# Attention scores of eight heads from 64-row operands spread through device memory, turned minima in all four graphs, and a new instruction order

## The edit

Queries and keys are projected once, with 128 columns each, into the two halves of one bank, and split into `qk_hi` and `qk_lo` by ScalarE and VectorE. The sync queue writes both parts twice to device memory, with four terms a feature (for the queries hi, lo, hi, lo; for the keys hi, hi, lo, lo), and reads them back so that a head lies on 64 rows; 1 MB is written and 1 MB read a graph, in rows of 1 KB. One matmul per head and half of the nodes then forms all four terms, 4 matmuls a pair. `FUSED` now holds all four graphs: the 32 exponentials of graphs 0 and 1 and VectorE's four copies of turned weights go, and two matmuls a head come to 16 heads. The result is written over the input tile. The lists of all engines are reordered: masks come early or late around the edges by distance, loads are issued in another order, and much else moves by a few places. The tail of TensorE's list is shown as the last piece.

```diff
-FUSED = range(2, BATCH)
+FUSED = range(BATCH)
 LAST = BATCH - 1
 DVE_KEEPS = tuple(() if a in FUSED else (3, 7) for a in range(BATCH))
...
-SPLIT_PARTS = [("conv1", D), ("wse", P), ("whh", 3 * D), ("wih", 6 * D), ("wq", HEADS * ROWS), ("wk", HEADS * ROWS)]
+SPLIT_PARTS = [("conv1", D), ("wse", P), ("whh", 3 * D), ("wih", 6 * D), ("wq", D), ("wk", D)]
...
-        q_round = sb("q_round", [P, 2, N], F32R)
-        q_minus = sb("q_minus", [P, 2, N], F32R)
-        k_hi = sb("k_hi", [P, 2, N], F32R)
-        k_lo = sb("k_lo", [P, 2, N], F32R)
+        qk_hi = sb("qk_hi", [P, 2, N], F32R)
+        qk_lo = sb("qk_lo", [P, 2, N], F32R)
+        q_rows = sb("q_rows", [P, PAIRS, N], F32R)
+        k_rows = sb("k_rows", [P, PAIRS, N], F32R)
+        q_spread = nc.dram_tensor("q_spread", (BATCH, P, TERMS, N), F32, kind="Internal").ap()
+        k_spread = nc.dram_tensor("k_spread", (BATCH, P, TERMS, N), F32, kind="Internal").ap()
...
+            def twice(part, c):
+                return part[:, c].bitcast(F32).rearrange("p (o n) -> p o n", o=1).broadcast_to([P, 2, N])
+
+            def load_spread_hi(a):
+
+                sp.wait_ge(ready["qk_hi"], a + 1)
+                sp.dma_start(q_spread[a, :, 0::2], twice(qk_hi, 0)).then_inc(spread["hi"], 16)
+                sp.dma_start(k_spread[a, :, 0:2], twice(qk_hi, 1)).then_inc(spread["hi"], 16)
+
+            def load_spread_lo(a):
+                sp.wait_ge(ready["qk_lo"], a + 1)
+                sp.dma_start(q_spread[a, :, 1::2], twice(qk_lo, 0)).then_inc(spread["lo"], 16)
+                sp.dma_start(k_spread[a, :, 2:4], twice(qk_lo, 1)).then_inc(spread["lo"], 16)
+
+            def load_heads(a, half):
+
+                sp.wait_ge(spread["hi"], 2 * 16 * (a + 1))
+                sp.wait_ge(spread["lo"], 2 * 16 * (a + 1))
+                if a > 0:
+                    sp.wait_ge(ready["score_p"], HEADS * (a - 1) + (half + 1) * HEADS // 2)
+                pairs = slice(half * PAIRS // 2, (half + 1) * PAIRS // 2)
+                for dst, src in ((q_rows, q_spread), (k_rows, k_spread)):
+                    by_pair = src[a].rearrange("(p r) j n -> (r j) p n", p=PAIRS)
+                    sp.dma_start(dst[:, pairs].bitcast(F32), by_pair[:, pairs]).then_inc(rows_ready[half], 16)
...
+            load_spread_hi(0)
+            load_spread_lo(0)
+            load_heads(0, 0)
+            load_heads(0, 1)
...
             batch_norm_roots()
+            masks(0)
             scaled_ident()
...
-            masks(0)
-            residual_conv(0)
+            near_edges(0)
             layer_norm(1, 1)
-            near_edges(0)
...
-            def round_keys(a):
-                act.wait_ge(ready["k_p"], a + 1)
-                act.activation(k_hi[:], score[1][:].rearrange("p (g n) -> p g n", g=2), ACT.Copy, scale=HD ** -0.5).then_inc(ready["k_hi"], 1)
-
-            def round_queries(a):
-                act.wait_ge(ready["q_p"], a + 1)
-                act.activation(q_round[:], node[:].rearrange("p (g n) -> p g n", g=2), ACT.Copy).then_inc(ready["q_round"], 1)
+            def round_heads(a):
+                act.wait_ge(ready["qk_p"], a + 1)
+                if a > 0:
+                    act.wait_ge(spread["hi"], 2 * 16 * a)
+                act.activation(qk_hi[:], node[:].rearrange("p (c n) -> p c n", c=2), ACT.Copy).then_inc(ready["qk_hi"], 1)
...
-            exponentials(0, 0)
...
-            def split_keys(a):
-                dve.wait_ge(ready["k_hi"], a + 1)
-                dve.scalar_tensor_tensor(out=k_lo[:], in0=score[1][:].rearrange("p (g n) -> p g n", g=2), scalar=HD ** -0.5,
-                                         in1=k_hi[:].bitcast(F32), op0=ALU.mult, op1=ALU.subtract).then_inc(ready["k_lo"], 1)
-
-            def split_queries(a):
-
-                dve.wait_ge(ready["q_round"], a + 1)
-                wait(dve, "score_p", HEADS * a)
-                dve.scalar_tensor_tensor(out=q_minus[:], in0=q_round[:].bitcast(F32), scalar=const("high_rows"),
-                                         in1=node[:].rearrange("p (g n) -> p g n", g=2), op0=ALU.mult, op1=ALU.subtract).then_inc(ready["q_minus"], 1)
+            def split_heads(a):
+                dve.wait_ge(ready["qk_hi"], a + 1)
+                if a > 0:
+                    dve.wait_ge(spread["lo"], 2 * 16 * a)
+                dve.tensor_tensor(qk_lo[:], node[:].rearrange("p (c n) -> p c n", c=2), qk_hi[:].bitcast(F32), ALU.subtract).then_inc(ready["qk_lo"], 1)
...
-            def project_heads(dst, w, name):
-                for g in range(2):
-                    last = product(dst[:, g * N:(g + 1) * N], w, g * P, (x3T_hi[:], x3T_lo[:]), start=g == 0, stop=g == 1)
-                last.then_inc(ready[name], 1)
-
-            def keys(a):
+            def heads(a):
 
                 if a == 0:
-                    pe.wait_ge(ready["het"], BATCH - 1)
-                    pe.wait_ge(ready["gate_tanh"], BATCH - 1)
-                    pe.wait_ge(ready["w_lo"], len(SPLIT_COLUMNS))
-                wait(pe, "shifted", T * HEADS * a)
+                    pe.wait_ge(ready["w_lo"], len(SPLIT_COLUMNS) + 1)
                 pe.wait_ge(ready["x3T_lo"], a + 1)
-                project_heads(score[1], "wk", "k_p")
-
-            def queries(a):
-                pe.wait_ge(ready["x3T_lo"], a + 1)
-                project_heads(node, "wq", "q_p")
+                for c, name in enumerate(("wq", "wk")):
+                    last = product(node[:, c * N:(c + 1) * N], name, 0, (x3T_hi[:], x3T_lo[:]), start=c == 0, stop=c == 1)
+                last.then_inc(ready["qk_p"], 1)
...
             def scores(a, pair):
 
-                if pair == 0:
-                    pe.wait_ge(ready["q_minus"], a + 1)
-                    pe.wait_ge(ready["k_lo"], a + 1)
+                if pair % (PAIRS // 2) == 0:
+                    half = 2 * pair // PAIRS
+                    pe.wait_ge(rows_ready[half], FILL * (a + 1))
                 both = (2 * pair, 2 * pair + 1)
                 seeded = (a, 2 * pair) not in EDGED
                 if seeded:
...
                 else:
                     wait(pe, "shifted", freed(a, pair))
                 for t in range(T):
-                    for k in (k_hi, k_lo):
-                        for h in both:
-                            rows, group = slice(ROWS * (h % GH), ROWS * (h % GH + 1)), h // GH
-                            last = pe.matmul(score_bank(a, h)[:, t * N:(t + 1) * N], q_minus[rows, group, t * P:(t + 1) * P], k[rows, group],
-                                             start=not seeded and k is k_hi, stop=k is k_lo, tile_position=(ROWS * (h % GH), 0),
-                                             skip_group_check=seeded)
-                            if t == T - 1 and k is k_lo:
-                                last.then_inc(ready["score_p"], 1)
+                    for h in both:
+                        first = 64 * (h % 2)
+                        rows = slice(first, first + TERMS * HD)
+                        last = pe.matmul(score_bank(a, h)[:, t * N:(t + 1) * N], q_rows[rows, pair, t * P:(t + 1) * P], k_rows[rows, pair],
+                                         start=not seeded, stop=True, tile_position=(first, 0), skip_group_check=seeded)
+                        if t == T - 1:
+                            last.then_inc(ready["score_p"], 1)
...
-            project(1)
+            turn_x3(3)
             turn_weights(2, 4)
+            heads(3)
             scores(2, 3)
             turn_weights(2, 5)
-            turn_x3(3)
+            turn_weights(2, 6)
             weigh(2, 0)
-            turn_weights(2, 6)
-            queries(3)
             turn_weights(2, 7)
-            keys(3)
             weigh(2, 1)
+            values(3)
+            turn_sums(2)
+            residual_last(0)
             scores(3, 0)
             scores(3, 1)
-            values(3)
+            turn_o(2)
             turn_weights(3, 0)
-            turn_sums(2)
             turn_weights(3, 1)
+            scores(3, 2)
```

More of the change, by code:

```diff
@@ L23 @@
 GH = P // ROWS
+PAIRS = HEADS // 2
+TERMS = 4
+FILL = 2 * 16
 TAPS = 17
@@ L50 @@
 SPLIT_EDGES = [0, START["wih"] - SPLIT_START, START["wq"] - SPLIT_START, SPLIT]
+Q_COLUMNS, K_COLUMNS = (slice(START[name] - SPLIT_START, START[name] - SPLIT_START + D) for name in ("wq", "wk"))
 SPLIT_COLUMNS = [slice(lo, hi) for lo, hi in zip(SPLIT_EDGES, SPLIT_EDGES[1:])]
@@ L232, in gnn_stack_kernel @@
         ready = {name: sem(f"{name}_ready") for name in products}
+        spread = {part: sem(f"spread_{part}") for part in ("hi", "lo")}
+        rows_ready = [sem(f"rows{half}_ready") for half in range(2)]
         split_loaded = [sem(f"split{k}_loaded") for k in range(len(SPLIT_COLUMNS))]
@@ L291, in _ @@
             load_x(1)
+            load_xT(3)
             load_adjT(1)
+            load_consts(LAYER_START, SPLIT_START, "layer_const")
+            load_x(2)
+            load_adjT(2)
+            load_adjT(3)
+            load_x(3)
+            load_split(0)
```

(241 more changed lines are left out.)

228 lines of the change are left out of this document (101 added, 127 removed).

## What the kernel has to compute

```python
q = (h @ W_q.T).reshape(b, n, H, HD).transpose(0, 2, 1, 3)
k = (h @ W_k.T).reshape(b, n, H, HD).transpose(0, 2, 1, 3)
v = (h @ W_v.T).reshape(b, n, H, HD).transpose(0, 2, 1, 3)
edge_bias = jnp.einsum('bij,h->bhij', edge, W_e[:, 0])
scores = jnp.einsum('bhid,bhjd->bhij', q, k) / math.sqrt(HD) + edge_bias
scores = jnp.where(adj_mask[:, None], scores, -jnp.inf)
attn = jax.nn.softmax(scores, axis=-1)
out = jnp.einsum('bhij,bhjd->bhid', attn, v)
return out.transpose(0, 2, 1, 3).reshape(b, n, D) @ W_o.T
```

## The kernel as it stood

| what | value |
|---|---|
| median of 3 runs | 146.78 us (146.77 to 147.49) |
| the profiled execution: its time, its span | 146.82 us, 144.9 us |
| busy in the span: TensorE matmul, weight load | 133.8 us (92%), 112.9 us (78%) |
| VectorE, ScalarE, GpSimd | 100.3 us (69%), 98.2 us (68%), 69.2 us (48%) |
| the chain that ended last: TensorE, GpSimd, ScalarE, VectorE, DMA, issue | 60%, 11%, 6%, 6%, 6%, 5% |

### Profiler output for the unedited kernel

The page is one execution under the profiler, slowest core; times in us unless marked ns, Lnnn a source line. Parts: engine busy times, 40 slices in busy tenths (PEclk is TensorE's granted clock), DMA queues, the critical chain, the costliest instruction groups (busy, mean ns, idle before and its releaser), DMA issues.

```text
span 144.9 us, 3281 instructions; the slowest of 8 cores (143.9 to 144.9 us)
## 1 busy us (share of the span) xinstructions
PE 133.8 (92%) x1102; PEld 112.9 (78%) x1102; DVE 100.3 (69%) x365; ACT 98.2 (68%) x229; POOL 69.2 (48%) x100
## 2 busy tenths in 40 slices
PE   6999788999899999999999999999999999899960
PEld 2475666899899987998997789999959987689530
DVE  6147567429579878989869188797785886397462
ACT  3448286992456668999996999997938755636520
POOL 2346785999304092130385902015760039998213
PEclk9999999999999999999999999999999999999998
DMA  4889997000000000000000000000010000000111
GB/s 109 160 232 274 328 297 264 14 0 0 7 0 0 0 0 5 0 0 2 5 0 0 7 0 0 0 5 2 0 36 5 0 0 0 0 5 2 41 36 36
DMA packets 4196, 6.78 MB, mean 47 GB/s; under 512 B 466, under 2 KB 2516, under 8 KB 4052
## 3 DMA queue, kind: packets, MB, share of 16 engines
q1 hardware_dynamic: 4180, 6.57, 15.5%
HBM read 6.05 MB, written 0.52 MB: 45 GB/s over the span
## 4 chain that ended last, share of the span: by engine, by line
PE 60%; POOL 11%; ACT 6%; DVE 6%; DMA 6%; issue 5%; SPq 4%; POOLq 0%; DVEq 0%; ACTq 0%
PE layer_bank_b L1382 11%; PE turn_bank L1522 8%; DMA adjT_in<-in_adjT 6%; PE att_bank L1549 5%; PE score_bank L1498 5%; POOL conv_lo L354 3%; SPq L251 3%; PE layer_bank_a L1413 3%; POOL mask L374 3%; PE node_bank L1337 2%; PE turn_bank L1528 2%; POOL nearT L391 2%; PE node_bank L1270 2%; PE node_bank L1344 1%; PE turn_bank L1312 1%
## 5 line engine op out<-in xcount | busy, mean ns | idle before, releaser
L319 POOL TENSOR_SCALAR var_eps<-moments 128x2 f32<-128x2 f32 x15 | 4.0, 270 | 51.3 <-DVE moments L897 51.0
L1058 DVE CUSTOM_DVE_ANT_0 weights<-score_bank,mask 128x256 f32<-128x256 f32 x44 | 16.2, 420 | 5.8 <-issue 4.1
L622 ACT ACTIVATE score_bank<-adj_in,minus_we 128x512 f32<-128x512 f32 x22 | 14.9, 692 | 4.3 <-DVE lowest L1058 4.3
L1522 PE MATMUL turn_bank<-consts,weights 128*128 128x128 f32 x112 | 17.1, 275 | 0.6 <-DVE lowest L1058 0.4
L630 ACT ACTIVATE weights<-weights,lowest 128x256 f32<-128x256 f32 x32 | 14.0, 508 | 0.9 <-DVE lowest L1058 0.9
L1522 PEld LDWEIGHTS turn_bank<-consts,weights 128*128 128x128 f32 x112 | 12.5, 140 | 2.1 <-issue 1.5
L366 POOL TENSOR_TENSOR edge<-edge,mask 128x512 f32<-128x512 f32 x10 | 11.7, 1168 | 0.8
L321 POOL TENSOR_TENSOR rstd<-var_eps,minus_half 128x2 f32<-128x2 f32 x15 | 11.0, 736 | 1.3
L639 ACT ACTIVATE weightsT<-turn_bank 128x512 f32<-128x512 f32 x12 | 7.2, 598 | 6.4 <-PE turn_bank L1528 6.2
L1382 PE MATMUL layer_bank_b<-c_lo,conv_hi 128*128 128x256 f32 x68 | 9.6, 288 | 0.0
L1277 PE MATMUL layer_bank_c<-idle 128*128 128x512 bf16 x27 | 8.3, 438 | 1.3 <-POOL idle L324 1.3
(11 more groups left out here) (266 smaller groups left out, 411.2 us busy)
## 6 DMA issues: line engine op xcount, KB each, us to landing
weightsT<-in_conv SPq DMA_DIRECT2D x1, 1088.0 KB, 12.7
adj_in<-in_adj SPq DMA_DIRECT2D x4, 256.0 KB, 6.6
adjT_in<-in_adjT SPq DMA_DIRECT2D x4, 256.0 KB, 8.5
xT_in<-in_xT SPq DMA_DIRECT2D x4, 128.0 KB, 5.7
x_in<-in_x SPq DMA_DIRECT2D x4, 128.0 KB, 9.7
consts<-in_packed SPq DMA_DIRECT2D x1, 512.0 KB, 8.7
consts<-in_packed SPq DMA_DIRECT2D x1, 384.0 KB, 10.1
out<-result SPq DMA_DIRECT2D x3, 128.0 KB, 1.7
```

The lines of the kernel that those rows point to most:

```text
L622: act.activation(score_bank(a, h)[:], adj_in[:, a].rearrange("p t m -> p (t m)"), ACT.Copy, scale=minus_we[:, h:h + 1]).then_inc(ready["se ...
L1058: dve.tensor_tensor_reduce(out=weights[:, h % GH, cols], in0=score_bank(a, h)[:, cols], in1=bias[:, cols], scale=1.0, scalar=HUGE, op0=ALU ...
L1522: last = pe.matmul(turn_bank(a, h)[:, k * N + t * P:k * N + (t + 1) * P], weights[:, h % GH, t * N + k * P:t * N + (k + 1) * P], const("id ...
```

## On the chip

Change in run time: +13.3%.

The changed kernel took 167.72 us, median of 3 runs (165.39 to 170.3), against 146.78 us. The ratio to the kernel before is 1.1332 with a 95% interval of 1.1283 to 1.1382; it leaves a disturbed run out, and by it the loss is 0.1332 x 146.78 = 19.6 us.

The account below looks back on a forecast made before the run. From about 40 us TensorE was taken as close to full, so its issue time was counted first; 146.8 - 1.5 (TensorE) - 1 (order) - 0.3 (ScalarE, VectorE) + 1.5 (exposed round trip) = 145.5 us, range 142.5 to 149.0 us.

Parts of the forecast that it names:

- The round trip takes 6 to 8 us with the splits, and 1 to 2 us of it are exposed, in the last graph alone.: Between `heads` and `scores`: write, read and splits take 6 to 8 us; other work covers all but 1 to 2 us.
- the strongest way to the slow side: Small packets make the round trip 9 to 10 us, TensorE stands 3 to 4 us in graph 3: 148.5 us; slower 0.28.
- the 5.5 us counted for it: Other work in TensorE's list between `heads` and `scores` in graph 3, some 5.5 us, to cover the round trip.
- A wait costs its length.: In the last graph, 1 to 2 us of exposed round trip were added to the time as 1.5 us.
- The new order gives 1 us.: Masks of 1.95 us each leave the way of the edges by distance near 32 and 51 us: 1 us less for both.
- TensorE is full, so 6.5 us fewer matmuls give 6.5 us.: On TensorE from about 40 us: 3.7 us less for scores over 16 pairs, 2.8 us less for projections.
- The price of a score matmul: On TensorE, a step of two heads' score matmuls takes 0.12 us; two steps fewer save a pair 0.23 us.
- The minima turned in graphs 0 and 1 cost 5.0 us of TensorE, and ScalarE's 14.0 us give only tenths back.: Subtracting minima for 16 more heads adds 5.0 us on TensorE; 14.0 us fewer ScalarE exponentials give some tenths of a microsecond.
- Products and minima together: On TensorE, cheaper scores and projections less the added minima matmuls: about 1.5 us less.

## Afterwards

### Why the prediction was wrong

The forecast was 145.5 us, faster; the kernel took 167.72 us, slower by a ratio of 1.1332. The main cause is the round trip of queries and keys through device memory: with all the changed arithmetic, the same order on the engines that compute and the same traffic, but with scores that need not wait for their own rows, the kernel took 154.07 us, some 12 us less than the 166.1 us of the changed kernel (the ratio times the 146.57 us that the kernel before took beside that run). In the old order the same wait weighs more: with the spread and the cheaper products alone the kernel took 184.18 us, and 145.53 us once the scores need not wait. The second cause is the new order: the same arithmetic without the wait took 147.98 us in the old order, so the new one costs 6.1 us. Along this path the steps are: cheaper products -1.0 us (146.57 to 145.53), turned minima +2.4 us (to 147.98), new order +6.1 us (to 154.07), round trip +12 us (to 166.1). Trip and order depend on each other: the new order costs 6.1 us where nothing waits for the trip, and where something does it leaves 8.7 us of waits on the slowest core, where the old order left 31.0 us.

- **The round trip takes 6 to 8 us with the splits, and 1 to 2 us of it are exposed, in the last graph alone.** This is the step that failed most. The mechanism was named, also as the strongest way to the slow side (9 to 10 us of trip, 148.5 us), but its size was wrong twice. The trip takes 11.3 us from the start of the rounding to the first score, 10.7 us from its end: a sync queue that needs 0.5 to 0.6 us for each issue, 3.3 us for the last write to land, 5.1 us for the first half of the rows. The estimate had been drawn from one store of 128 KB that landed in 1.7 us; here four writes and then four reads of 256 KB are in flight together. And all four graphs waited, 2.4, 0.9, 2.0 and 3.3 us (8.7 us in all on the slowest core), not only the last. In the last graph the cover was longer than the 5.5 us counted for it, 8.4 us in the kernel without the wait, or more would have been exposed. The Trainium skill, page "DMA: Bandwidth & Descriptors", section "Anatomy of one DMA", gives a fit for DMAs of the GpSimd path, about 2.0 us fixed plus bytes at 436 GB/s, and puts most of the fixed part down to the confirmation of the write; for 256 KB that makes an estimate of 2.6 us a hop. The medians measured here, on the sync queue, are above it, 2.7 to 3.4 us for the writes and 3.4 to 4.5 us for the reads.
- **A wait costs its length.** The forecast added 1.5 us for 1 to 2 us of exposed trip. Behind the waits of the first and last graph TensorE ran at a granted clock of 0.50 to 0.63, 1.2 GHz for the most part, and four transposes took 1.09 us instead of 0.60 us. With idle matmuls in the waits the ratio fell from 1.1332 to 1.1159, some 2.5 us; where they reached up to the scores the clock stayed at 1.00, and on a core of the same run where they ended 1.84 us short it fell to 0.50. The Trainium skill, page "TensorE: Matmul & The Clock Gate", section "HAM oscillation", describes a matmul kernel in which every wait for DMA brought TensorE back at half its clock. The waits of 2.43 and 3.33 us on the slowest core agree with that; those of 0.89 and 2.03 us do not, the clock behind them stayed at 1.00. Waits of 8.7 us and 2.5 us of clock leave about 1 us of the 12 us; the other engines, which stood idle with TensorE, start late behind it as well, but what that costs was not measured by itself.
- **The new order gives 1 us.** It costs 6.1 us. The forecast looked at masks moved out of the way near 32 and 51 us and not at what the order does to the end. Without the trip the last projection issues its last matmul at 125.4 us and the first score of the last graph starts at 133.75 us in the new order; with the same arithmetic in the old order these are 124.3 and 127.15 us. So the attention of the last graph starts 6.6 us later, and nothing behind it makes that up. The work between the two is no additional work: TensorE has issued some 30 matmuls fewer ahead of the projection than in the old order (865 against 897). Moving them behind it would have cost nothing if the projection had come earlier by as much; it came 1.1 us later, after 8.3 us of idle TensorE instead of 6.2 us. Which of the moved steps holds it back was not tested.
- **TensorE is full, so 6.5 us fewer matmuls give 6.5 us.** The price of a score matmul was right: a pair's scores went from 0.67 to 0.43 us. The gain was 1.0 us. TensorE showed 9.95 of 10 us busy, but its busy time overlaps pipelined matmuls, and it was not what paced the kernel alone: with the products cheaper its waits for the edges by distance grew from 0.7 to 2.4 us and GpSimd's share of the chain that ended last from 11% to 25%. More than a third of that share is the edges of the last graph, GpSimd's work from 118 to 132 us; TensorE reaches its last weighted sums only 0.2 us before what follows from them is ready, so by this trace a still faster TensorE would have waited there.
- **The minima turned in graphs 0 and 1 cost 5.0 us of TensorE, and ScalarE's 14.0 us give only tenths back.** The sign was right: 2.4 us in the old order, half the term. How much of the rest is a TensorE whose queue is worth less than its length, as for the products, and how much is ScalarE's saving, was not measured. Products and minima together were forecast at -1.5 us and measured at +1.4 us.

### What to carry to other kernels

A layout change through device memory is priced from the last write of the producer to the first use: each issue on the queue, the landing of the last write, the landing of the reads, at the size and number really in flight; and it is paid once for every tile whose cover is shorter. Cover is not free: work put between producer and consumer costs nothing only as far as the producer comes earlier by it, and where something else holds the producer back, the work is paid in the last tile. An engine that looks full gives back its saved time only if the next engine on the chain can also go faster: here, with busy shares of two more engines near 90%, 1.0 of 6.5 us of saved matmuls came back, and 2.4 of 5.0 us of added ones was paid.

### What the runs showed of the hardware that was not expected

Waits of much the same length on TensorE came out both ways. With idle matmuls in the waits, one that ended 1.84 us short was followed by a granted clock of 0.50 in 64 to 66 us, while a neighbour without that idle stretch stayed at 1.00. In the changed kernel a wait of 1.39 us on core 4, before the last graph, was followed by 0.58, but one of 2.46 us on core 0, before the third graph, by 1.00, as was the one of 2.03 us on the slowest core. So in these traces the length of such a wait alone does not say whether the clock falls. In the kernel with the spread alone in the old order, four waits of up to 8.9 us went with a mean clock of 0.884 to 0.917. About 8 MB of further writes and reads in rows of 1 KB, on the other hand, cost little: with all of it in flight, but nobody waiting for it, the kernel took 145.53 us, less than the 146.57 us without. Since it also had fewer matmuls, and since GpSimd's busy time rose from 69.2 to 70.7 us, a cost of its own, some tenths of a microsecond or more, stays possible.
